# First layer's 4-bit codes: from 32-bit words packed by ScalarE to byte planes read by VectorE

## The chip, the cores and the metric

One Trainium2 chip; the program runs on all 8 of its cores, each with its own inputs for x. A core has TensorE (PE; PEld is its weight loads), VectorE (DVE), ScalarE (ACT), GpSimd (POOL) and SyncE (SP), which here issues every DMA. Each engine runs its own instructions in order and waits on semaphores for the others. The metric is the device time of the slowest core, in microseconds.

## The reference, cut to what matters

Two layers over x of (4, 512, 256). Each is x + attention(norm(x)) * silu(ffn(norm(x))). Only layer 0's feed-forward network concerns us: three matrices (gate, up, down) of 4-bit codes, each with one scale for 32 inputs:

```python
low = W_packed & 15
high = W_packed >> 4 & 15
idx = jnp.stack([low, high], axis=-1).reshape(N, -1)
vals = NVFP4_LUT[idx]
vals = vals.reshape(N, K // block, block) * scales[:, :, None]
...
inter = gelu * up
out = jnp.einsum('tn,hn->th', inter, Wd)
```

W_packed comes as int32, though only its lowest byte holds codes. A code is three bits of magnitude and one of sign. Layer 0's attention has 16 heads of 16, causal. Layer 1 (attention, then a mixture of experts) is not touched.

## The kernel before, in words

Two cores share one of the four sequences. In layer 0 each computes the whole sequence of 512 positions; in layer 1 its own 256.

**Codes to weights.** A matrix lies in SBUF as 128 partitions x 2048 codes of 32 bits (`fp4.codes`, in the profile fp_codes). It is worked off in two halves of 1024 columns, so there are six units: units 0, 1, 2 are the first halves of gate, up and down, units 3, 4, 5 the second halves (`UNITS`). A unit takes these steps:

1. SP loads it, 512 KB (`load_codes`, L439). One of two semaphores is used in turn, so a load waits until the one two units earlier has landed.
2. ScalarE packs it: every fourth byte, made a 16-bit number (`unit_pack`, L819, fp_packed; two buffers).
3. VectorE makes the bits of a 16-bit float out of it (`unit_bits`): for each of the two codes of a byte, one tensor_scalar that masks and shifts the magnitude (L949) and one for the sign (L950), 128x1024 each; then one OR over both, 128x2048 (L952). `code` and `sign` are single buffers, so it first waits until the products of the unit before are done (`w_done`).
4. Four products (`unit_weights`, L378): for each code of a byte, the bits times the high and times the low part of the scales. The results are the 16-bit high and low parts of the weights, b_wffn (gate, up) or b_wdown (down). Unit 0's are made by GpSimd, all others by VectorE.

The scales go through DRAM: split into a high and a low part, written as rows (L481), and read back spread over the partitions (`spread_scales`, L448).

**The loop.** After normalisation, projections and four heads' row maxima comes a loop of 19 steps, s = 0 to 18, the same on every engine; the order in it is written by hand. In step s the kernel is at head h = s - 1 of the attention and at chunk f = s - 2 of the network's 16 hidden chunks.

- TensorE: the head's scores with keys as rows (L624, L630), the hidden products of gate and of up (L86, b_wffn), scores of a later head for its maxima (`maxima_scores`, L598), the weighted values (L650), the down product (L86, b_wdown). `maxima_scores(m)` waits until VectorE has read the maxima of head m - 1, since both use the same three PSUM banks.
- ScalarE: exponentials of the head (L889), the high half of the hidden chunk before (L895), GELU's square (L900), then a pack if the step has one, the high half of the head's probabilities (`probs_hi`, L407), GELU's tanh (L920).
- GpSimd: the low half of the hidden chunk before (L395), then the low half of the head's probabilities, which needs `probs_hi` (L566). Both subtract the high half from the 32-bit value in SBUF.
- VectorE: GELU's cubic argument (L1057, needs the square), row maxima of a later head out of PSUM (L961; in step 2 of two heads, 5 and 6), the rest of GELU (L1071, needs the tanh; L1079), the outputs of a pair of heads, then bits and products of a unit if the step has one.

Where the units stand is set by `late_units`: bits and the first two products of units 2, 3, 4, 5 come at the end of VectorE's steps 1, 4, 6, 8, the last two products a step later. Units 0 and 1 come ahead of the loop, unit 1's products in step 1. ScalarE packs unit 2 in step 1, and units 3, 4, 5 in steps 2, 5, 7:

```python
for u in late_units(s - 1):
    if u + 1 < len(UNITS):
        unit_pack(u + 1)
...
if 0 <= h < P_HI_ON_ACT:
    probs_hi(act, h)
```

SP's order around it: x, scales, the weights of q and k, codes of unit 0, weights of v, the rows of scales, spread scales 0, other weights, codes 1, spread 1, codes 2, then moves of the attention, and from unit 3 on codes and scales in turn.

## Time and profile before

| what | value |
|---|---|
| time, median of 3 runs | 359.79 us (359.02 to 360.69) |
| span of the profiled execution, slowest core (core 2) | 358.6 us |
| spans of the 8 cores | 352.1 to 358.6 us |
| busy of the span: TensorE, VectorE, ScalarE, GpSimd | 87%, 80%, 58%, 50% |
| load of a unit's codes | 512 KB, six times, median 8.8 us from issue to landing |
| layer 0 | up to about 172 us; its loop about 34 to 161 us |

The span runs from the first to the last instruction of the core; a run's time also holds what lies around it. In a timeline a row gives the start, the duration, the engine, the line, the operation, output <- input, the shape, how many were merged, and in brackets the idle time of the engine just before it with what ended it. Names are those of the program with buffer numbers left out, and b_ stands for the prefix of layer 0, fp_ for that of the codes' buffers: b_g is any of GELU's four buffers, b_nm the row maxima, b_ex the exponentials, b_pT the probabilities in halves, b_hT the hidden chunk in halves, bank a PSUM bank.

### The profile page before, as it was taken

What the parts mean: (1) busy time and instruction counts of PE and PEld (TensorE: products, weight loads), DVE (VectorE), ACT (ScalarE), POOL (GpSimd) and SP (SyncE); (2) the same over time, 40 slices, a digit from 0 to 9 for tenths busy, and PEclk for the clock granted to TensorE, in tenths of its full rate; (3) what the DMA queues carried; (4) which work ended last, traced back from release to release, by engine and by line L of the source; (5) the groups of instructions that cost most, each with busy time, mean ns of one, the idle gap of its engine ahead of it and who ended that gap; (6) DMA issues with size and microseconds to landing.
All of it is one profiled execution on the core that took longest, in us unless ns stands there. A gap on an engine that the chain in (4) does not pass through costs nothing. (4 is left out here: it accounts for less than half of the span.)

```text
span 358.6 us, 7342 instructions; the slowest of 8 cores (352.1 to 358.6 us)
## 1 busy us (share of the span) xinstructions
PE 310.8 (87%) x2757; PEld 209.5 (58%) x2757; DVE 286.6 (80%) x648; ACT 208.1 (58%) x370; POOL 179.9 (50%) x119
## 2 busy tenths in 40 slices
PE   5697759999799879999978997897999888898994
PEld 1243224455445545665557775676878787777883
DVE  5959987999996766788788789999988936759854
ACT  4457634586547657655686675565887835535331
POOL 8582215466544465732257466254577655547100
PEclk9899657999989999999999999899999999989998
DMA  7482595000003012400423421123354350550000
GB/s 205 113 174 96 139 226 151 1 4 2 1 2 117 3 60 60 121 1 2 122 95 114 108 72 58 62 60 96 88 142 134 96 161 25 174 177 18 0 2 29
DMA packets 16071, 29.69 MB, mean 83 GB/s; under 512 B 2850, under 2 KB 10532, under 8 KB 16036
## 3 DMA queue, kind: packets, MB, share of 16 engines
q1 hardware_dynamic: 16036, 29.22, 29.7%
q8 instruction: 22, 0.36, 0.5%
q14 instruction: 13, 0.11, 0.1%
HBM read 27.94 MB, written 1.25 MB: 81 GB/s over the span
## 5 line engine op out<-in xcount | busy, mean ns | idle before, releaser
L566 POOL TENSOR_TENSOR b_pT<-b_ex,b_pT 128x1280 f16<-128x1280 f32 x16 | 42.0, 2625 | 28.5 <-ACT b_pT L407 28.5
L86 PE MATMUL bank<-s_xT,b_wffn 128*128 128x512 f16 x192 | 50.9, 408 | 4.0 <-DVE b_g L1071 4.0
L1224 POOL TENSOR_TENSOR s_w<-s_stage_pieces,s_w 128x1600 f16<-128x1600 f32 (+2 forms) x13 | 39.9, 3068 | 17.7 <-ACT s_w L1215 17.1
L1343 POOL TENSOR_TENSOR a_pn<-a_ex,a_pn 128x768 f16<-128x768 f32 x16 | 26.4, 1650 | 43.1 <-DVE a_pn L1621 43.1
L889 ACT ACTIVATE b_ex<-bank 128x512 f32<-128x512 f32 (+1 forms) x48 | 21.8, 527 | 32.8 <-PE bank L630 32.7
L395 POOL TENSOR_TENSOR b_hT<-b_gp,b_hT 128x512 f16<-128x512 f32 x15 | 20.4, 1362 | 35.3 <-ACT b_hT L895 35.3
L86 PE MATMUL bank<-s_xo,s_w 128*128 128x256 f16 x300 | 35.7, 275 | 0.0
L86 PEld LDWEIGHTS bank<-s_xT,b_wffn 128*128 128x128 f16 x192 | 17.8, 103 | 24.7 <-DVE b_g L1071 5.1
L86 PEld LDWEIGHTS bank<-s_xo,s_w 128*128 128x128 f16 x300 | 29.6, 99 | 3.8
L961 DVE CUSTOM_DVE_ANT_0 b_masked<-bank,b_causal 128x512 bf16<-128x512 f32 (+1 forms) x64 | 27.4, 485 | 2.4 <-PE bank L598 2.4
L86 PE MATMUL bank<-b_wdown,b_hT 128*128 128x256 f16 x192 | 24.4, 278 | 2.6 <-POOL b_hT L395 2.3
L86 PE MATMUL bank<-s_wv,s_xT 128*128 128x128 f16 x384 | 24.1, 219 | 0.0
L86 PE MATMUL bank<-s_xT,s_wqk 128*128 128x512 f16 x96 | 23.3, 379 | 0.8 <-PEq L427 0.8
L86 PE MATMUL bank<-s_w,m_hT 128*128 128x256 f16 x150 | 19.5, 284 | 4.9 <-DVE m_hT L1836 4.8
L1215 ACT ACTIVATE s_w<-s_stage_pieces 128x1600 f16<-128x1600 f32 (+2 forms) x13 | 18.6, 1427 | 8.5 <-DMA s_stage_pieces<-in_w 8.5
L1521 ACT ACTIVATE a_ex<-a_ex,a_nbias 128x512 f32<-128x512 f32 (+1 forms) x32 | 19.6, 613 | 5.2 <-DVE a_nbias L1606 4.6
L86 PEld LDWEIGHTS bank<-s_wv,s_xT 128*128 128x128 f16 x384 | 22.2, 98 | 0.2
L86 PEld LDWEIGHTS bank<-b_wdown,b_hT 128*128 128x128 f16 x192 | 17.9, 100 | 6.2 <-POOL b_hT L395 3.5
L598 PE MATMUL bank<-b_ks,b_qs 48*128 48x512 f16 (+1 forms) x64 | 13.4, 323 | 7.7 <-DVE b_nm L961 5.6
L86 PEld LDWEIGHTS bank<-s_w,m_hT 128*128 128x128 f16 x150 | 14.8, 101 | 8.2 <-DVE m_hT L1836 6.0
L86 PE MATMUL bank<-a_pt,a_vv 128*128 128x256 f16 (+1 forms) x192 | 19.3, 252 | 0.0
L1842 DVE SCALAR_TENSOR_TENSOR m_gb<-m_gt,bank 128x512 f32<-128x512 f32 (+1 forms) x13 | 8.6, 664 | 13.3 <-ACT m_gt L1808 13.3
(232 smaller groups left out, 742.8 us busy)
## 6 DMA issues: line engine op xcount, KB each, us to landing
s_stage_pieces<-in_w SPq DMA_DIRECT2D x8, 800.0 KB, 5.4
fp_codes<-in_codes SPq DMA_DIRECT2D x6, 512.0 KB, 8.8
s_stage_pieces<-in_w SPq DMA_DIRECT2D x4, 768.0 KB, 5.7
b_stage<-in_wqk SPq DMA_DIRECT2D x4, 512.0 KB, 4.2
s_stage_pieces<-in_wo SPq DMA_DIRECT2D x4, 512.0 KB, 4.2
s_stage_pieces<-in_wqk SPq DMA_DIRECT2D x4, 512.0 KB, 5.5
fp_scale_hi<-scale_rows_hi SPq DMA_DIRECT2D x6, 256.0 KB
fp_scale_lo<-scale_rows_lo SPq DMA_DIRECT2D x6, 256.0 KB
```

Of the source, the lines that this page charges most:

```text
L86: mm = pe.matmul(out, lhs[c][a], rhs[c][b], start=start and c == 0 and i == 0, stop=stop and c == n - 1 and i == 2, skip_group_check=True)
L395: eng.tensor_tensor(hT[:, s % 2, 1, :], gp[:, :], hT[:, s % 2, 0, :], ALU.subtract).then_inc(h_lo, 1)
L566: pool.tensor_tensor(pT[:, h % 2, 1, :], ex[:, h % 2, :], pT[:, h % 2, 0, :], ALU.subtract).then_inc(p_lo, 1)
L598: mm = pe.matmul(X[b][:, col:col + w], q[:, i * P:(i + 1) * P], k[:, 0:w], start=True, stop=True, skip_group_check=True)
L889: act.activation(ex[:, h % 2, c0:c1], X[b][:, 0:c1 - c0], ACT.Exp).then_inc(exp_done, 1)
L961: ins = dve.tensor_tensor_reduce(out=masked[:, b * T + col:b * T + col + w], in0=X[b][:, col:col + w], in1=causal[:, T - w:T], scale=-1.0, ...
L1215: act.activation(hi, full, ACT.Copy).then_inc(self.hi_done, 1)
L1224: eng.tensor_tensor(lo, full, hi, ALU.subtract).then_inc(self.lo_done, 1)
L1343: pool.tensor_tensor(pn[:, n % 2, 1, :], ex[:, n % 2, :], pn[:, n % 2, 0, :], ALU.subtract).then_inc(pn_lo, 1)
L1521: act.activation(s, s, ACT.Exp, bias=nbias[:, n % 2, i:i + 1], scale=-1.0, accum_out=rsum[:, n % 2, i:i + 1]).then_inc(exp_done, 1)
L1842: dve.scalar_tensor_tensor(out=gb[:, par, 0:w], in0=gt[:, par, 0:w], scalar=1.0, in1=GB[par][:, 0:w], op0=ALU.add, op1=ALU.mult).then_inc( ...
```

## The change

The host lays the codes out as four planes of bytes, and the kernel loads only the plane of the lowest byte: 256 KB for a whole matrix in one DMA, three in all, each with its own semaphore, all issued early. The bytes lie in SBUF as 16-bit words (`fp4.words`, fp_words), 512 words for a half; the host's order of the columns is such that the low bytes of a half's words are its first 512 codes and the high bytes its last 512. ScalarE's packs are gone. VectorE's `unit_bits` reads the words straight away: for each of two codes in a byte, for each of two bytes in a word, one tensor_scalar for the magnitude and one for the sign, 128x512 each, with masks and shifts from the table `PLACES` (one of them shifts to the right). So there are eight in place of four; the OR and the products stay.

```diff
+PLACES = ((((0x0007, 9), (0x0008, 12)), ((0x0700, 1), (0x0800, 4))),
+          (((0x0070, 5), (0x0080, 8)), ((0x7000, -3), (0x8000, 0))))
...
-                def load_codes(u):
-                    m, half = UNITS[u]
-                    cols = slice(half * HALF0, (half + 1) * HALF0)
-                    if u >= LOADS:
-                        sp.wait_ge(codes_loaded[u % LOADS], 16 * (u // LOADS))
-                    sp.dma_start(fp4.codes[m][:, cols], A[f"codes{m}"][:, cols]).then_inc(codes_loaded[u % LOADS], 16)
+                def load_codes(m):
+                    sp.dma_start(fp4.words[m][:, :, :].rearrange("p h w -> p (h w)").bitcast(U8),
+                                 A[f"codes{m}"][0]).then_inc(codes_loaded[m], 16)
...
-                def unit_pack(u):
-                    m, half = UNITS[u]
-                    act.wait_ge(codes_loaded[u % LOADS], 16 * (u // LOADS + 1))
-                    if u >= 2:
-                        act.wait_ge(code_ready, u - 1)
-                    act.activation(fp4.packed[:, u % 2, :],
-                                   fp4.codes[m][:, half * HALF0:(half + 1) * HALF0].bitcast(U8)[:, 0:4 * HALF0:4],
-                                   ACT.Copy).then_inc(pack_done, 1)
...
-                    for u in late_units(s - 1):
-                        if u + 1 < len(UNITS):
-                            unit_pack(u + 1)
...
-                    byte = fp4.packed[:, u % 2, :]
-                    dve.wait_ge(pack_done, u + 1)
+                    m, half = UNITS[u]
+                    word = fp4.words[m][:, half, :]
+                    dve.wait_ge(codes_loaded[m], 16)
                     if u:
                         dve.wait_ge(w_done, 4 * u)
-                    for nib, (mask, up, sign, top) in enumerate(((0x07, 9, 0x08, 12), (0x70, 5, 0x80, 8))):
-                        done(dve.tensor_scalar(fp4.code[:, nib, :], byte, mask, up, ALU.bitwise_and, ALU.logical_shift_left))
-                        done(dve.tensor_scalar(fp4.sign[:, nib, :], byte, sign, top, ALU.bitwise_and, ALU.logical_shift_left))
+                    for nib, in_bytes in enumerate(PLACES):
+                        for b, places in enumerate(in_bytes):
+                            for part, (mask, up) in zip((fp4.code, fp4.sign), places):
+                                out = part[:, nib, b * WORDS:(b + 1) * WORDS]
+                                done(dve.tensor_scalar(out, word, mask, abs(up), ALU.bitwise_and,
+                                                       ALU.logical_shift_left if up >= 0 else ALU.logical_shift_right))
```

ScalarE in step 2, from the last exponential of head 1 to the first of head 2; before:

```order
L889 ACTIVATE b_ex<-bank 128x256
L900 ACTIVATE b_g<-bank 128x512
L819 ACTIVATE fp_packed<-fp_codes 128x1024
L407 ACTIVATE b_pT<-b_ex 128x1280
L920 ACTIVATE b_g<-b_g 128x512
L889 ACTIVATE b_ex<-bank 128x512 x2
```

And now:

```order
L881 ACTIVATE b_ex<-bank 128x256
L892 ACTIVATE b_g<-bank 128x512
L414 ACTIVATE b_pT<-b_ex 128x1280
L907 ACTIVATE b_g<-b_g 128x512
L881 ACTIVATE b_ex<-bank 128x512 x2
```

The copy into the probabilities' high half (b_pT) follows the square directly. Steps 5 and 7 change in the same way.

SP at the start, from the weights of v (in the profile b_ex, whose memory they use) to the spread scales of unit 0; before:

```order
L439 DMA fp_codes<-in_codes 128x1024
L478 DMA b_ex<-in_wqkv 128x2x256
L481 DMA scale_rows_hi<-fp_each_hi 128x3x128
L481 DMA scale_rows_lo<-fp_each_lo 128x3x128
L448 DMA fp_scale_hi<-scale_rows_hi 128x1x1024
L448 DMA fp_scale_lo<-scale_rows_lo 128x1x1024
```

And now:

```order
L442 DMA fp_words<-in_codes 128x2048
L482 DMA b_ex<-in_wqkv 128x2x256
L442 DMA fp_words<-in_codes 128x2048 x2
L487 DMA scale_rows_hi<-fp_each_hi 128x3x128
L487 DMA scale_rows_lo<-fp_each_lo 128x3x128
L452 DMA fp_scale_hi<-scale_rows_hi 128x1x1024
L452 DMA fp_scale_lo<-scale_rows_lo 128x1x1024
```

The codes of the second and third matrix stand ahead of the rows of scales; the five later loads of codes are gone from the queue.

## Rows read from the trace of the kernel before

**Rows 1.** Spans of the cores: the slowest one, and its mean granted TensorE clock.

```profile
core 2: 358.6 us, clock 0.948
```

**Rows 2.** Timeline of core 2, ScalarE: start, duration, operation, idle time and its releaser.

```profile
50.18 1.06 ACT L819 ACTIVATE fp_packed<-fp_codes 128x1024 uint16<-128x1024 uint8 x1 [7.11 <-DMA fp_codes<-in_codes]
```

**Rows 3.** Timeline of core 2, VectorE, steps 1 to 3.

```profile
38.73 3.09 DVE L378 TENSOR_TENSOR b_wffn<-fp_code,fp_scale_hi 128x1024 f16<-128x1024 f16 x1
...
41.75 0.68 DVE L378 TENSOR_TENSOR b_wffn<-fp_code,fp_scale_lo 128x1024 f16<-128x1024 f16 x1
...
43.73 0.43 DVE L949 TENSOR_SCALAR fp_code<-fp_packed 128x1024 uint16<-128x1024 uint16 x1
...
44.08 0.42 DVE L950 TENSOR_SCALAR fp_sign<-fp_packed 128x1024 uint16<-128x1024 uint16 x1
...
45.20 1.23 DVE L952 TENSOR_TENSOR fp_code<-fp_code,fp_sign 128x2048 uint16<-128x2048 uint16 x1
...
47.67 0.68 DVE L1057 SCALAR_TENSOR_TENSOR b_g<-b_g,bank 128x512 f32<-128x512 f32 x1
...
52.95 0.69 DVE L1071 SCALAR_TENSOR_TENSOR b_g<-b_g,bank 128x512 f32<-128x512 f32 x1 [1.31 <-ACT b_g L920]
...
58.67 0.69 DVE L1057 SCALAR_TENSOR_TENSOR b_g<-b_g,bank 128x512 f32<-128x512 f32 x1 [2.43 <-ACT b_g L900]
```

**Rows 4.** Timeline of core 2, GpSimd, steps 1 and 2.

```profile
38.66 2.61 POOL L566 TENSOR_TENSOR b_pT<-b_ex,b_pT 128x1280 f16<-128x1280 f32 x1 [9.17 <-ACT b_pT L407]
...
52.48 2.62 POOL L566 TENSOR_TENSOR b_pT<-b_ex,b_pT 128x1280 f16<-128x1280 f32 x1 [11.20 <-ACT b_pT L407]
```

**Rows 5.** Timeline of core 2, TensorE, steps 2 and 3.

```profile
49.21 1.31 PE L598 MATMUL bank<-b_ks,b_qs 48*128 48x512 f16 x4 [5.59 <-DVE b_nm L961]
...
50.46 2.74 PE L86 MATMUL bank<-s_xT,b_wffn 128*128 128x512 f16 x6
...
53.66 1.24 PE L624 MATMUL bank<-b_qs,b_ks 50*128 50x512 f16 x4
...
58.88 1.47 PE L86 MATMUL bank<-s_xT,b_wffn 128*128 128x512 f16 x6
```

**Rows 6.** Timeline of core 5, the same stretch: ScalarE and TensorE.

```profile
49.16 1.06 ACT L819 ACTIVATE fp_packed<-fp_codes 128x1024 uint16<-128x1024 uint8 x1 [7.77 <-DMA fp_codes<-in_codes]
...
53.65 1.12 PE L624 MATMUL bank<-b_qs,b_ks 50*128 50x512 f16 x4
```

**Rows 7.** Timeline of core 2, step 7: GpSimd, ScalarE, VectorE and TensorE.

```profile
85.31 1.64 POOL L395 TENSOR_TENSOR b_hT<-b_gp,b_hT 128x512 f16<-128x512 f32 x1 [1.93 <-ACT b_hT L895]
...
85.52 1.08 ACT L819 ACTIVATE fp_packed<-fp_codes 128x1024 uint16<-128x1024 uint8 x1
...
85.97 1.53 DVE L378 TENSOR_TENSOR b_wffn<-fp_code,fp_scale_hi 128x1024 f16<-128x1024 f16 x1
...
86.46 1.29 ACT L407 ACTIVATE b_pT<-b_ex 128x1280 f16<-128x1280 f32 x1
...
87.42 0.68 DVE L378 TENSOR_TENSOR b_wffn<-fp_code,fp_scale_lo 128x1024 f16<-128x1024 f16 x1
...
87.83 2.73 POOL L566 TENSOR_TENSOR b_pT<-b_ex,b_pT 128x1280 f16<-128x1280 f32 x1 [0.89 <-ACT b_pT L407]
...
89.36 0.39 PE L624 MATMUL bank<-b_qs,b_ks 50*128 50x512 f16 x1 [0.85 <-DVE b_nm L961]
```

**Rows 8.** Timeline of core 2, VectorE's waits behind four of the units.

```profile
19.22 0.69 DVE L1025 SCALAR_TENSOR_TENSOR b_raw<-bank,b_raw 128x512 f16<-128x512 f32 x1 [1.22 <-ACT b_raw L846]
...
37.08 0.69 DVE L961 CUSTOM_DVE_ANT_0 b_masked<-bank,b_causal 128x512 bf16<-128x512 f32 x1 [0.41 <-PE bank L598]
...
76.09 0.69 DVE L1071 SCALAR_TENSOR_TENSOR b_g<-b_g,bank 128x512 f32<-128x512 f32 x1 [0.16 <-ACT b_g L920]
...
110.30 0.69 DVE L1057 SCALAR_TENSOR_TENSOR b_g<-b_g,bank 128x512 f32<-128x512 f32 x1 [1.50 <-ACT b_g L900]
```

**Rows 9.** Timeline of core 2, GpSimd's first product of unit 0.

```profile
19.46 2.12 POOL L378 TENSOR_TENSOR b_wffn<-fp_code,fp_scale_hi 128x1024 f16<-128x1024 f16 x1 [4.91 <-DMA fp_scale_lo<-scale_rows_lo]
```

More of the change, by code:

```diff
@@ L234 @@
 LOADS = 2
+WORDS = HALF0 // 2
+PLACES = ((((0x0007, 9), (0x0008, 12)), ((0x0700, 1), (0x0800, 4))),
+          (((0x0070, 5), (0x0080, 8)), ((0x7000, -3), (0x8000, 0))))
 class Fp4Buffers:
@@ L241, in __init__ @@
         sb = lambda n, s, d: ctx.enter_context(nc.sbuf_tensor("fp4_" + n, s, d))
-        self.codes = [sb(f"codes{m}", [P, MLP], I32) for m in range(3)]
+        self.words = [sb(f"words{m}", [P, 2, WORDS], U16) for m in range(3)]
         self.scales = [[sb(f"scale_{n}{m}", [P, MLP], dt) for m in range(3)] for n, dt in (("hi", BF16), ("lo", F16))]
-        self.packed = sb("packed", [P, 2, HALF0], U16)
         self.code, self.sign = sb("code", [P, 2, HALF0], U16), sb("sign", [P, 2, HALF0], U16)
@@ L315, in layer0 @@
             sem(n) for n in ("qk_loaded", "vo_loaded", "biases_loaded", "other_loaded", "constants_made"))
-        codes_loaded = [sem(f"codes_loaded{u}") for u in range(LOADS)]
+        codes_loaded = [sem(f"codes_loaded{m}") for m in range(3)]
         scales_loaded = [sem(f"scales_loaded{u}") for u in range(LOADS)]
         each_loaded, each_split, each_out = sem("each_loaded"), [sem(f"each_part{a}") for a in range(2)], sem("each_out")
-        pack_done, bits, code_ready, w_done = sem("packed"), sem("bits"), sem("code_ready"), sem("w_done")
+        bits, code_ready, w_done = sem("bits"), sem("code_ready"), sem("w_done")
         qkvo_hi, qkvo_lo = sem("qkvo_hi"), sem("qkvo_lo")
@@ L478, in _ @@
                 sp.dma_start(qst[:, :, 2 * D:3 * D], w0[:, :, 2 * D:3 * D]).then_inc(vo_loaded, 16)
+                for m in (1, 2):
+                    load_codes(m)
                 for a, part in enumerate((fp4.each_hi, fp4.each_lo)):
@@ L486, in _ @@
                 sp.dma_start(bost, A["bo0"]).then_inc(other, 16)
-                load_codes(1)
                 spread_scales(1)
-                load_codes(2)
                 for i in range(2):
@@ L499, in _ @@
                 for u in range(3, len(UNITS)):
-                    load_codes(u)
                     spread_scales(u)
@@ L836, in _ @@
                 ln.copy_out(act, 0)
-                unit_pack(0)
                 act.wait_ge(vo_loaded, 16)
@@ L867, in _ @@
                 projected_hi(3)
-                unit_pack(1)
                 projected_hi(4)
@@ L913, in _ @@
                         probs_hi(act, h)
-                    if s == 1:
-                        unit_pack(2)
                     if 0 <= f < NCH0:
@@ L1891, in fp4 @@
             s = scales.T[:, order]
-        return c.reshape(P, MLP), s.reshape(P, P)
+        c = c.reshape(P, 2, 2, HALF0 // 2).transpose(0, 1, 3, 2).reshape(P, MLP)
+        byte_planes = np.ascontiguousarray(c.astype("<i4")).view(np.uint8).reshape(P, MLP, 4).transpose(2, 0, 1)
+        return byte_planes, s.reshape(P, P)
     host = {}
```

## The prediction, made before the run

> **What bounds the kernel now.** I read the spans of the cores first: the profiled execution's slowest core needs 358.6 us [rows 1]; the median of the runs is 359.79, so 1.2 us lie around the span. All sums below are made on that span and end with + 1.2. The chain that ended last has only the last five microseconds of layer 1 in it and tells nothing here, so I read the stretch that the change touches, the steps s = 1 to 8 of layer 0's loop (37 to 111 us), in order of time, engine by engine.
>
> ScalarE first, because it holds the most striking row: in step 2 it stands still for 7.11 us, until 50.18, for the codes of unit 3; then it packs them for 1.06 us [rows 2]. The change takes this wait away. The question is who needs ScalarE there. VectorE works without a gap from 37.08 to 51.64: four products of unit 1 from 38.73, the bits of unit 2 from 43.73, two of its products, one step of GELU at 47.67, then the row maxima of heads 5 and 6. Only at the end of that does it wait 1.31 us for ScalarE's tanh [rows 3, 8]. TensorE waits 5.59 us, until 49.21, and the one it waits for is VectorE's maxima; from there it runs on through the hidden product (50.46) to the scores of head 2 (53.66) [rows 5]. So TensorE takes its pace in step 2 from VectorE, not from ScalarE. A second core shows it: on core 5 the pack began at 49.16, 1.02 us earlier, and its TensorE still reached the scores of head 2 at 53.65 [rows 6], within 0.01 us of core 2. The stall is long, but nothing that ends late waits for it. In step 3 VectorE in turn waits 2.43 us for a square that follows TensorE [rows 3], so even its 1.31 us would come back as a longer wait there.
>
> One more thing is in these rows. VectorE's first product of unit 1 took 3.09 us, the next 0.68 [rows 3]. In the first one's time GpSimd ran a subtraction of probabilities, 38.66 to 41.27 [rows 4], and the product ended 0.55 us after it. The same in step 7: GpSimd's subtraction ended at 86.95, and the product that had begun at 85.97 ended at 87.50, after 1.53 us [rows 7]. So a VectorE operation of this kind, begun while GpSimd works in SBUF, waits until GpSimd's instruction is over. GpSimd waits too, but only for the operation in progress: it issued at 85.31, got in between two VectorE operations, and its op took 1.64 us.
>
> **The change part by part.**
>
> *The packs.* Six packs of 1.05 us leave ScalarE. Those of units 0, 1 and 2 stand ahead of waits for TensorE and give nothing. Those of units 3, 4 and 5 stand in steps 2, 5 and 7 right ahead of the copy that makes the high half of a head's probabilities, and GpSimd's subtraction follows that copy. Their going moves the subtraction forward; what this meets is the main term.
>
> *Step 2.* ScalarE was free at 43.07 (50.18 less 7.11). It now copies head 1 at once, 1.3 us [rows 7], and GpSimd can start its 2.62 us [rows 4] at about 44.4 instead of 52.48. In the kernel before VectorE had the memory to itself there, because ScalarE stood still. Now GpSimd gets in at the next boundary between two VectorE operations and the bits of unit 2, begun at 43.73, stop until it is through. Price by the nearest row: 3.09 - 0.68 = 2.41 us [rows 3]. Bounds: 0, if GpSimd should not stop operations of this form; 2.62, the whole subtraction. I take 2.4: that row is the same GpSimd instruction against the same VectorE line, a few us earlier. It lies on the path: VectorE has no gap up to the maxima that TensorE waits 5.59 us for. What is late next is TensorE's hidden product, then step 3 as a whole. **+2.4.**
>
> *Step 7.* The pack of unit 5 began at 85.52, the copy behind it at 86.46; the copy would now begin 0.9 us earlier and end near 86.85. GpSimd's previous subtraction ends at 86.95, so the next can be asked for at once, not at 87.83. VectorE's second product began at 87.42 [rows 7]. In the kernel before that product came first by 0.4 us; now GpSimd asks 0.5 us ahead of it, the first product ends near 87.5, GpSimd goes next, and the second product waits out its 2.6 us. Price again 2.4 (bounds 0 and 2.62). On the path: TensorE's next scores, at 89.36, already wait 0.85 us for VectorE [rows 7]. **+2.4.** In step 5 the copy is earlier too, but the VectorE operations in that time read PSUM, and such a one is not held: GELU's at 52.95 lasted 0.69 us [rows 3] in the midst of GpSimd's 52.48 to 55.10 [rows 4]. It costs 0.
>
> *The bits.* Four operations of 128x1024 become eight of 128x512. The wide ones last 0.42 to 0.43 and start 0.35 apart [rows 3]. Bounds for a half one: 0.17 (half) and 0.35 (no less than now), that is 0 to +1.4 us a unit. A price between: 128x2048 took 1.23 and 128x1024 took 0.68 [rows 3], so the part that does not shrink with the width is 0.13 of a duration; (0.42 - 0.13) / 2 + 0.13 = 0.28, less the 0.08 by which neighbours overlap, is 0.20 from start to start. Eight times that is 1.6 against four times 0.34, 1.35: +0.25 a unit. The Trainium skill (VectorE: DVE Perf Modes, "The DRAIN you can't avoid") says that the next operation does not start before the pipe of the last is empty, and puts the fixed part of one at about 150 cycles of 0.96 GHz. By that page an estimate is (150 + 128) / 0.96 = 0.29 us for each short one and 0.42 for each wide one, +0.63 a unit, and the sum would come to 366.0. The trace does not bear that out for the wide ones, which start before the last has ended.
>
> Where the 0.25 lies: unit 0 ahead of a wait of 1.22 us, unit 1 ahead of one of 0.41 for TensorE, unit 5 ahead of one of 1.50 [rows 8]; nothing, as long as these waits stand, and 0.25 each without them. Unit 3 comes ahead of a wait of 0.16 for a tanh that the missing pack of step 5 makes earlier: +0.1. Units 2 and 4 lie in VectorE's unbroken stretches: **+0.5**. Together **+0.6**.
>
> *The loads.* Three of 256 KB in place of six of 512 KB, all early. The codes of matrices 1 and 2 now stand in SP's queue ahead of the two writes of the scale rows and of the scales that are spread from them: 768 KB of codes there in place of 512. GpSimd's first product waits for the scales until 19.46 [rows 9]; its four of 2.12 end at 28, and the first to need them is VectorE's bits of unit 1, which must begin 0.41 + 4 x 0.34 + 1.23, some 3 us, ahead of 37.08: 6 us of cover. Later SP no longer waits for codes, and spreads and maxima can only go out earlier. Zero; should the scales come more than 6 us late, the excess would count.
>
> **Sum:** 358.6 + 2.4 + 2.4 + 0.6 = 364.0, and + 1.2 = **365.2 us**, 1.5% slower. The profile's own spread between cores doesn't matter to this: all eight show the same order of these instructions.
>
> **The rivals.**
>
> *One collision only* (step 2, while in step 7 the second product still slips in first, the order there being decided by half a microsecond): 365.2 - 2.4 = 362.8. For it: 0.4 us is all that separated them before. Against: the pack is worth twice that.
>
> *No collision:* GpSimd waits for VectorE's whole run of short operations instead of getting in between. Then only the bits are left: 360.4, at the most optimistic price of the bits 359.8; within the 0.5% (358.0 to 361.6) that a measurement of this kernel can tell from no change. Against it stands the 1.64 us row in step 7, where GpSimd did get in between.
>
> *Faster, the stall was on the path.* TensorE's 5.59 us in step 2 would then be put down to the wrong engine, and really wait for ScalarE, in a chain from the pack to the scores. It decides if TensorE in step 2 needs the probabilities or the tanh rather than the maxima. Then those 5.6 us come off and VectorE's extra work is hidden: 358.6 - 5.6 + 0.6 + 1.2 = 354.8. For it: 7.11 us is the longest idle time of ScalarE there. Against: the code makes TensorE wait there for the maxima of head 5 and for exponentials of step 2's beginning, which ScalarE had made before the stall; and cores 2 and 5.
>
> **How the numbers follow.** Both collisions 66%, one 14%, none 12%, faster 8%. The likeliest gives 365.2. Its upper end: bits of units 2 and 4 at the bound add 2.3, 367.5; TensorE idles longer in step 7, and at the half clock the same hidden product took 2.74 against 1.47 us [rows 5], 1.3 more, once, gives 366.5; I put the end at 368.0. The lower end reaches to one collision with bits at no cost, 362.2, and a GpSimd instruction that VectorE meets only halfway, 361.5. That holds the first two cases, 80%. Slower by over 0.5%: 0.80; within: 0.12; faster: 0.08.
>
> **What would show it.** Step 2: GpSimd's subtraction for head 1 near 44.5, one VectorE operation among unit 2's bits or products lasting about 2.6 us longer, the scores that began at 49.21 near 52, and no wait of ScalarE for codes. Step 7: the second product of unit 4 lasting about 3 us. The short bits starting 0.20 apart. From step 9 on every interval as before. I am wrong if the maxima of step 2 come no later than before, if TensorE's wait in step 2 shrinks, or if the time after step 9 moves by itself.

## The result, and the profile after

The changed kernel takes 368.56 us (median of 6, 366.77 to 370.99), the kernel before 360.24 (median of 6): a ratio of 1.0236, with a 95% interval of 1.0189 to 1.0284. It is slower by 8.3 us, in the direction of the forecast, but by 3 us more than its 5.4, and just outside its range.

Where a comparison below gives undisturbed spans, it is the median span of all cores with a mean granted clock of 0.93 or more, since in some executions, of the kernel before as well, pairs of cores ran below that and 10 to 30 us late. On this measure the kernel before takes 355.9 us (270 spans, between 354.6 and 356.7 beside the various runs) and the changed one 363.3 (48 spans).

Spans of the profiled execution first ([rows 1] of before); a run's time lies 1.8 us above its slowest core here:

```profile
core 0: 367.7 us, clock 0.932
core 1: 364.4 us, clock 0.947
core 2: 359.3 us, clock 0.955
...
core 4: 357.9 us, clock 0.957
```

The changed kernel, step 2, core 0: first ScalarE, GpSimd and VectorE in the timeline, then TensorE.

```profile
42.99 1.26 ACT L414 ACTIVATE b_pT<-b_ex 128x1280 f16<-128x1280 f32 x1
...
44.33 2.77 POOL L569 TENSOR_TENSOR b_pT<-b_ex,b_pT 128x1280 f16<-128x1280 f32 x1 [3.04 <-ACT b_pT L414]
...
44.16 0.29 DVE L940 TENSOR_SCALAR fp_code<-fp_words 128x512 uint16<-128x512 uint16 x1
44.36 0.29 DVE L940 TENSOR_SCALAR fp_sign<-fp_words 128x512 uint16<-128x512 uint16 x1
44.56 2.69 DVE L940 TENSOR_SCALAR fp_code<-fp_words 128x512 uint16<-128x512 uint16 x1
47.17 0.28 DVE L940 TENSOR_SCALAR fp_sign<-fp_words 128x512 uint16<-128x512 uint16 x1
...
50.36 0.68 DVE L1048 SCALAR_TENSOR_TENSOR b_g<-b_g,bank 128x512 f32<-128x512 f32 x1
...
51.91 1.31 PE L601 MATMUL bank<-b_ks,b_qs 48*128 48x512 f16 x4 [8.27 <-DVE b_nm L952]
...
57.93 2.34 PE L86 MATMUL bank<-s_xT,b_wffn 128*128 128x512 f16 x5
```

The answer to [rows 2 to 5] is as forecast. ScalarE copies head 1 at 42.99 without a stall, GpSimd starts at 44.33 instead of 52.48, and one short VectorE operation, 0.29 us wide elsewhere, lasts 2.69, until GpSimd is through. The scores that TensorE began at 49.21 begin at 51.91. The pause before them is 8.27 us here and 8.3 to 10.5 on all the cores; before, it was 5.59 on core 2 and 5.4 to 7.8 on all. The last line was in the forecast only as an upper end of the range: six microseconds after the pause the hidden products still run at half speed (2.34 us for five; at the full clock six took 1.47, [rows 5]).

Step 7 ([rows 7] of before), same core, GpSimd, VectorE and TensorE:

```profile
92.10 3.36 POOL L569 TENSOR_TENSOR b_pT<-b_ex,b_pT 128x1280 f16<-128x1280 f32 x1 [0.19 <-ACT b_pT L414]
...
90.94 2.07 DVE L943 TENSOR_TENSOR fp_code<-fp_code,fp_sign 128x2048 uint16<-128x2048 uint16 x1
93.03 2.98 DVE L385 TENSOR_TENSOR b_wffn<-fp_code,fp_scale_hi 128x1024 f16<-128x1024 f16 x1
95.94 0.68 DVE L385 TENSOR_TENSOR b_wffn<-fp_code,fp_scale_lo 128x1024 f16<-128x1024 f16 x1
...
97.88 1.51 PE L627 MATMUL bank<-b_qs,b_ks 50*128 50x512 f16 x4 [3.99 <-DVE b_nm L952]
...
99.93 2.74 PE L86 MATMUL bank<-s_xT,b_wffn 128*128 128x512 f16 x6
```

The second collision is there as well: on this core the hidden chunk's subtraction holds the OR (2.07 for 1.22) and the probabilities' subtraction the first product (2.98); on core 2 they hold the first (1.53) and the second product (3.09), as forecast. TensorE waits 3.99 us instead of 0.85, and its next hidden product again runs at half speed.

And this I did not forecast: step 5 on core 0, GpSimd's subtraction of the hidden chunk and VectorE's two products of unit 3; under them the same on core 2.

```profile
77.25 1.16 POOL L402 TENSOR_TENSOR b_hT<-b_gp,b_hT 128x512 f16<-128x512 f32 x1 [3.43 <-ACT b_hT L887]
...
76.68 0.69 DVE L385 TENSOR_TENSOR b_wffn<-fp_code,fp_scale_hi 128x1024 f16<-128x1024 f16 x1
77.29 1.67 DVE L385 TENSOR_TENSOR b_wffn<-fp_code,fp_scale_lo 128x1024 f16<-128x1024 f16 x1
```

```profile
75.43 1.55 POOL L402 TENSOR_TENSOR b_hT<-b_gp,b_hT 128x512 f16<-128x512 f32 x1 [3.81 <-ACT b_hT L887]
...
74.67 0.69 DVE L385 TENSOR_TENSOR b_wffn<-fp_code,fp_scale_hi 128x1024 f16<-128x1024 f16 x1
75.28 0.68 DVE L385 TENSOR_TENSOR b_wffn<-fp_code,fp_scale_lo 128x1024 f16<-128x1024 f16 x1
```

On core 0 GpSimd begins 0.04 us ahead of the second product, which then takes 1.67 us; on core 2 the product begins 0.15 us ahead of GpSimd's row, and it is GpSimd that needs longer. A third collision, decided by 0.2 us between the two cores. Step 6 repeats it (84.02, 1.65). The same happens once more with unit 5, to which the forecast gave nothing; on core 0:

```profile
111.03 1.29 POOL L402 TENSOR_TENSOR b_hT<-b_gp,b_hT 128x512 f16<-128x512 f32 x1 [3.27 <-ACT b_hT L887]
...
111.22 1.65 DVE L385 TENSOR_TENSOR b_wdown<-fp_code,fp_scale_lo 128x1024 f16<-128x1024 f16 x1
```

It repeats at 117.93 (1.65).

To see where all the time went I take the start of GELU's cubic operation (L1057 before, L1048 after) as the mark of a step. The first number is its start in step 2, the others are the intervals from one step to the next; all are means over the eight cores of one profiled execution. The two lowest rows split the difference: held is the time by which VectorE's operations ran longer than the shortest of their line and shape, idle is VectorE's idle time; in the first column both count from 30 us on, in the last they are the sum up to step 17.

| kernel | step 2 at | to 3 | to 4 | to 5 | to 6 | to 7 | to 8 | to 9 | to 10 | to 11 | to 12 | step 17 at |
|---|---|---|---|---|---|---|---|---|---|---|---|---|
| before | 48.53 | 9.86 | 7.51 | 7.78 | 6.11 | 8.40 | 7.20 | 8.14 | 6.07 | 6.13 | 7.21 | 154.08 |
| after | 51.16 | 10.47 | 7.36 | 8.71 | 6.43 | 11.03 | 7.12 | 9.15 | 6.32 | 5.71 | 6.85 | 161.44 |
| difference | 2.63 | 0.61 | -0.15 | 0.93 | 0.32 | 2.63 | -0.08 | 1.01 | 0.25 | -0.42 | -0.36 | 7.36 |
| of it held | 2.38 | -0.47 | 0.01 | 0.82 | 0.61 | 2.33 | -0.02 | 0.90 | 0.49 | 0.00 | 0.01 | 7.06 |
| of it idle | -0.13 | 1.15 | 0.31 | -0.10 | -0.22 | 0.00 | 0.00 | -0.16 | -0.20 | -0.37 | -0.28 | 0.00 |

So up to step 17 held operations make up 7.06 of the 7.36 us: the two collisions that were forecast 4.71, unit 3 (to steps 5 and 6) 1.43, unit 5 (to steps 9 and 10) 1.39, less 0.47 in step 3, where before, the subtraction of head 1 held the last products of unit 2. The other 0.3 us are more work, the short operations. The longer idle time to steps 3 and 4, while TensorE's clock is still low, comes back in the later steps.

Core by core these intervals take few values. To step 3 they are 11.0 us on five cores after (0, 1, 3, 5, 7) and 9.5 to 9.7 on the others; before, 11.0 on one. To step 5 they are 9.0 to 9.3 on those five, 7.8 on the others. To step 9 they are 9.1 to 10.2 on six cores after, 9.3 on two before. After, it is held operations that make this interval long on cores 0, 1, 3 and 7 (1.3 to 1.6 us, at the full clock), idle time on cores 5 and 6 and on the two before.

The slowest core, 0, does not leave the loop last: its step 17 stands at 162.81, that of cores 1, 3 and 5 at 163.55 to 163.90. It needs 204.9 us from there to its end, those three 200.9; before, the slowest, core 2, needed 203.8, the others 199.4 to 201.3. Between the two slowest cores lie 9.1 us, 8.0 of them up to step 17. The cores of one execution also lie further apart than before (357.9 to 367.7 against 352.1 to 358.6). So the time of the slowest grew by about 1 us more than the mean; why is open.

### The profile page after: what moved, and what is told of

It reads as the page before. It is cut to its first block and busy times, and to the rows that moved or that the text cites. A ratio compares the mean times of both kernels' runs of the same rounds, so it can differ in the third digit from the quotient of the medians.

```text
span 367.7 us, 7353 instructions; the slowest of 8 cores (357.9 to 367.7 us)
## 1 busy us (share of the span) xinstructions
PE 315.9 (86%) x2757; PEld 211.0 (57%) x2757; DVE 296.7 (81%) x672; ACT 202.6 (55%) x364; POOL 181.0 (49%) x119
## 5 line engine op out<-in xcount | busy, mean ns | idle before, releaser
L86 PE MATMUL bank<-s_xT,b_wffn 128*128 128x512 f16 x192 | 52.8, 419 | 1.6 <-DVE b_g L1062 1.5
L569 POOL TENSOR_TENSOR b_pT<-b_ex,b_pT 128x1280 f16<-128x1280 f32 x16 | 43.2, 2700 | 18.8 <-ACT b_pT L414 18.8
L86 PE MATMUL bank<-s_xo,s_w 128*128 128x256 f16 x300 | 36.7, 280 | 0.0
L86 PE MATMUL bank<-s_w,m_hT 128*128 128x256 f16 x150 | 18.6, 275 | 4.8 <-DVE m_hT L1827 4.7
L627 PE MATMUL bank<-b_qs,b_ks 50*128 50x512 f16 (+1 forms) x64 | 14.4, 328 | 5.5 <-DVE b_nm L952 4.8
```

Source lines behind the costliest of these rows:

```text
L86: mm = pe.matmul(out, lhs[c][a], rhs[c][b], start=start and c == 0 and i == 0, stop=stop and c == n - 1 and i == 2, skip_group_check=True)
L569: pool.tensor_tensor(pT[:, h % 2, 1, :], ex[:, h % 2, :], pT[:, h % 2, 0, :], ALU.subtract).then_inc(p_lo, 1)
L627: pe.matmul(X[b][:, col:col + w], ks[first:first + ROWS, row, kb * P:(kb + 1) * P], qs[first:first + ROWS, row, kb * P:T], start=n == 0, s ...
```

## Experiments

### Taking the collisions away

In these, ScalarE runs GELU's tanh ahead of the copy of the probabilities' high half, in step 2, in step 7 or in both. GpSimd's subtraction then stands behind VectorE's cubic step, that is behind the unit's products.

```diff
-                    if 0 <= h < P_HI_ON_ACT:
+                    if 0 <= h < P_HI_ON_ACT and s not in TANH_FIRST:
                         probs_hi(act, h)
                     if 0 <= f < NCH0:
...
                         act.activation(gt, ga, ACT.Tanh, scale=GELU_K * GELU_C).then_inc(gt_r, 1)
+                    if 0 <= h < P_HI_ON_ACT and s in TANH_FIRST:
+                        probs_hi(act, h)
```

Step 2 alone:

> The changed kernel, but in step 2 ScalarE runs GELU's tanh ahead of the copy that makes head 1's high half, so that GpSimd's subtraction cannot start before VectorE has done its cubic step. Theory (GpSimd's subtraction stops VectorE's bits, and the longer pause of TensorE then keeps its clock low): the 2.6 us operation among unit 2's bits becomes a short one, the maxima that TensorE waits for end some 2.5 to 3 us sooner, the half clock ends sooner, and of the 8.3 us that the change cost 3 to 5 go: 363.5 to 365.5. Rival (the order on ScalarE is irrelevant, VectorE lost the time to its eight short operations): no change, 368.6. Rival (the held subtraction is the next to be waited for): 367 or more.

Step 7 alone:

> The changed kernel with the same swap in step 7 alone. Theory: GpSimd's subtraction of head 6 falls behind the two products of unit 4, so the second product takes 0.7 us in place of 3.1, TensorE's 3.3 to 4.0 us of waiting shrink to about 1, and its next hidden product runs at the full clock (1.47 in place of 2.45 to 2.74 us): 3 to 4.5 us off, 364 to 365.5. Rival (time lost by the short operations): 368.6. Rival (only the order is moved, another VectorE operation meets the subtraction): 368.

Both, and the last of three repeats of it:

> The changed kernel with the swap in steps 2 and 7. Theory: both collisions go, what is left of the change is the 0.5 us of eight short operations in units 2 and 4: 360.5, within 0.5% of the kernel before. Rival (a third cause, for example the loads' new place at the start or the clock by itself): 362.5 or more. Rival (the 7 us stall of ScalarE was worth something and only the collisions hid it): 357 or less.

> The changed kernel with tanh ahead of the high half in steps 2 and 7, once more for a ratio on undisturbed cores. Theory: 1.00 to 1.006 of the kernel before. Rival (half clock and the collisions of steps 5 and 6 stay by themselves): 1.008 or more.

Measured, undisturbed spans: step 2 alone 358.65 us (30), step 7 alone 359.75 (20; 361.25 with the four spans at a clock between 0.92 and 0.93 counted in), both 357.0 (130 in four runs), against 363.3 for the change and 355.9 before. Of the 7.4 us by these medians, 4.65 go with the first collision alone, 2.05 to 3.55 with the second alone, and 6.3 with both. By the mean start of step 17 in one profiled execution of each, 3.8 of 7.36 go with the first alone (157.67), 3.0 with the second alone (158.47), 5.5 with both (155.94, in the last run). The last run's ratio is 1.0014 of the kernel before (0.9968 to 1.0059). The longer half clock and the further collisions go with them for the most part, though neither was touched: to step 5 the mean interval is 8.13 with both taken away (after 8.71, before 7.78), to step 9 8.39 (9.15, 8.14). Not all is as before: to step 10 it is 6.79 (before 6.07), and two of the eight cores still have 9.0 to 9.2 to step 5. But the rival with a third, independent cause (1.008 or more) falls, and with it the new places and sizes of the loads, which are in this kernel too. Step 2 in that kernel, core 0, VectorE, ScalarE and GpSimd:

```profile
43.88 0.29 DVE L943 TENSOR_SCALAR fp_code<-fp_words 128x512 uint16<-128x512 uint16 x1
44.09 0.29 DVE L943 TENSOR_SCALAR fp_sign<-fp_words 128x512 uint16<-128x512 uint16 x1
...
47.28 0.68 DVE L1051 SCALAR_TENSOR_TENSOR b_g<-b_g,bank 128x512 f32<-128x512 f32 x1
...
47.99 0.63 ACT L908 ACTIVATE b_g<-b_g 128x512 f32<-128x512 f32 x1 [6.29 <-DVE b_g L1051]
48.53 1.25 ACT L415 ACTIVATE b_pT<-b_ex 128x1280 f16<-128x1280 f32 x1
...
49.86 2.61 POOL L570 TENSOR_TENSOR b_pT<-b_ex,b_pT 128x1280 f16<-128x1280 f32 x1 [9.25 <-ACT b_pT L415]
```

None of unit 2's operations here is held: eight starts 0.20 to 0.21 apart. ScalarE stands idle for 6.29 us again, this time for VectorE, and step 2 stands at 48.84 in the mean (before 48.53).

### One part of the change alone

The kernel before with the codes of unit 3 loaded early, so that only the stall goes:

```diff
                 load_codes(2)
+                load_codes(3)
...
                 for u in range(3, len(UNITS)):
-                    load_codes(u)
+                    if u > 3:
+                        load_codes(u)
```

> The kernel before with one move: the codes of unit 3 are loaded directly behind those of unit 2, so that ScalarE does not stall for them in step 2; packs, 32-bit words and wide operations stay. Theory (the stall kept GpSimd out of VectorE's way): the stall goes, the subtraction of head 1 starts near 45.5 us, one of VectorE's operations on unit 2 lasts 2.4 us longer, the maxima of step 2 come 2.4 us later, and with the longer half clock the kernel is slower by 2.4 to 5: 362.5 to 365. Rival (the stall was on the path): 355 or less. Rival (neither): 360.

Only eight of its spans are undisturbed; their median is 357.8 us, 2.65 over that of the kernel before beside it (355.15, 16 spans). Step 2 of core 6, ScalarE, GpSimd, VectorE and TensorE, shows what happens; the intervals of this core from step 3 to step 17 are those of the kernel before:

```profile
42.81 1.05 ACT L821 ACTIVATE fp_packed<-fp_codes 128x1024 uint16<-128x1024 uint8 x1
43.75 1.26 ACT L407 ACTIVATE b_pT<-b_ex 128x1280 f16<-128x1280 f32 x1
...
45.09 2.72 POOL L568 TENSOR_TENSOR b_pT<-b_ex,b_pT 128x1280 f16<-128x1280 f32 x1 [3.29 <-ACT b_pT L407]
...
45.27 2.83 DVE L952 TENSOR_SCALAR fp_sign<-fp_packed 128x1024 uint16<-128x1024 uint16 x1
...
52.14 1.31 PE L600 MATMUL bank<-b_ks,b_qs 48*128 48x512 f16 x4 [8.69 <-DVE b_nm L963]
```

A wait of 7 us is gone, and from the first of unit 2's bits (44.25) to TensorE's scores 7.89 us pass, where before it were 5.48 (43.73 to 49.21, [rows 3, 5]): 2.41 more, all of it in the held operation (2.83 for 0.42). The rival "the stall was on the path" falls: the stall was what kept GpSimd out of VectorE's way.

The kernel before with each bits operation cut in two:

```diff
+                        for b in range(2):
+                            c = slice(b * (HALF0 // 2), (b + 1) * (HALF0 // 2))
+                            done(dve.tensor_scalar(fp4.code[:, nib, c], byte[:, c], mask, up, ALU.bitwise_and, ALU.logical_shift_left))
+                            done(dve.tensor_scalar(fp4.sign[:, nib, c], byte[:, c], sign, top, ALU.bitwise_and, ALU.logical_shift_left))
```

> The kernel before with one move: each of the four operations on the bits of a unit is cut into two of 128x512; packs, loads and order stay. Theory: 0.25 us a unit, of which units 2 and 4 lie on the path, and no collision of its own in step 2 and step 7: VectorE's cubic step of step 2 stands 0.25 us later, and the kernel takes 0.5 to 1 us more, 360.7 to 361.2. Rival (by the Trainium skill's page VectorE: DVE Perf Modes, section The DRAIN you can't avoid: 0.63 us more a unit): 361.5 to 362, the short operations 0.29 us apart. Rival (the longer bits alone tip the order of GpSimd's subtractions in steps 5 to 8): 2 to 4 us more.

Ratio 1.0026 (0.9978 to 1.0073): the 0.5 to 1 us forecast lie inside, and the interval can't tell them from nothing. The rival with starts 0.29 us apart falls by the trace: they are 0.20 to 0.21 apart. Step 2 stands at 48.80 (before 48.53) and the interval to step 7 is 8.97 (8.40); of the latter 0.3 come from one core, core 2, whose interval was 11.1 (the others 8.7): there unit 4's second product is held (89.91, 3.09), though the packs stand. That core had met the half clock to step 3 (11.0), and the third collision stands there too: VectorE's second product of unit 3 and GpSimd's subtraction in step 5.

```profile
73.38 1.29 POOL L395 TENSOR_TENSOR b_hT<-b_gp,b_hT 128x512 f16<-128x512 f32 x1 [3.27 <-ACT b_hT L895]
...
73.57 1.64 DVE L378 TENSOR_TENSOR b_wffn<-fp_code,fp_scale_lo 128x1024 f16<-128x1024 f16 x1
```

Before, core 2 had that half clock too (11.0), and its interval to step 5 was 8.1; here it is 9.3, and 9.0 to 9.3 on the five cores of the change. Two more cores with wide operations had it, 0 and 1 of the run with the early codes (up to step 17 they run as the kernel before does, like its core 6): 11.0 to step 3, 7.8 and 8.0 to step 5. With short operations and GpSimd free to start, all 22 undisturbed cores that needed 11.0 to step 3 (in the profiles of this run, the change, the swaps and the products of zeros below) need 9.0 to 9.3 to step 5. So the third collision takes both, the later step 3 and the 0.25 us that the short operations add.

### The clock

The changed kernel, in which TensorE adds products of zeros to a bank of the down product while it waits:

```diff
+                def keep_busy(at, when, n):
+                    if at == when:
+                        zeros4 = zeros[:, :].rearrange("p (a q) -> p a q", a=1).broadcast_to([P, NT, P])
+                        for _ in range(n):
+                            pe.matmul(FB[0][:, :].rearrange("p (a q) -> p a q", a=NT), zeros[:, :], zeros4, start=False, stop=False,
+                                      skip_group_check=True)
...
+                    keep_busy(s, 7, 10)
                     if 0 <= h < H0 and not late:
                         key_scores(h)
...
                     for m in maxima_heads(s):
+                        keep_busy(m, 6, 16)
                         maxima_scores(m)
```

> The changed kernel, collisions left as they are, but TensorE fills its pause with products of zeros that are added to a bank of the down product: 16 of 128x512 in step 2 ahead of the scores of head 6, 10 in step 7 ahead of the scores of head 6 with keys as rows. Results are the same. Theory (part of the cost is the half clock that follows the pause): the stretch at half clock after step 2 and after step 7 gets shorter, the six products that took 2.74 us take nearer 1.47, and 1.5 to 3.5 us come off: 365 to 367. Rival (the collisions alone are the cost, the clock does not matter as TensorE has slack): 368.6. Rival (the fills themselves get in the way where the clock stays low, 16 x 0.43 = 6.9 us of the 8.3 us pause): 369 or more.

Undisturbed spans: 360.2 us (16). But not for the reason given. The ten products of step 7 stood a step ahead of the pause, which is at the start of step 8; they made TensorE late, with it ScalarE's copy and GpSimd's subtraction, and on core 0 that subtraction began at 89.25, when VectorE's second product (88.64, 0.69 us) was as good as done. The interval to step 7 fell from 11.03 to 8.54 (four undisturbed cores): a collision taken away by accident. Of the clock it says nothing. With the products in both pauses, `keep_busy(m, 6, 22)` and `keep_busy(s, 8, 14)`:

> The changed kernel with its collisions, where TensorE fills both pauses with products of zeros: 22 ahead of the scores of head 6 in step 2, and 14 at the beginning of step 8, where the pause of 3.3 to 4.0 us stands in the trace (in the run before they stood a step too early, ahead of the pause). Theory (the half clock behind the pauses is 1 to 3 us of the cost): interval from step 2's to step 3's cubic step 9.3 to 9.8 us on all cores in place of 11.0 on five, from step 8's to step 9's 7.8 in place of 9.5; the collisions in step 2 and step 7 stay as they are (step 7's interval 11.0); 365 to 366.5. Rival (the clock has no share): as the changed kernel, 368.6. Rival (the fills run over where the clock is low as the pause begins): 22 x 0.45 = 9.9 us, 1 us more on such cores.

Ratio 1.0127 (1.0034 to 1.0220), 366.0 us. It looks like the 2.5 us expected, but the reason is not in the trace: to step 3 the mean interval is 10.68 (after 10.47), to step 9 9.13 (9.15), step 17 stands at 162.56 (161.44), and the median span of the cores is 362.6 (363.3). Only the slowest core of the profiled execution is less slow (364.9 against 367.7). The windows of core 4 (us, busy time of the five engines, granted clock, share of DMA, GB/s) show why:

```profile
44.00:48.00 4.00, 4.00 (x20) 1.76 (x18) 4.00 (x3) 0.60 (x1) 2.85 (x1) 1.00 0.99 201
48.00:52.00 4.00, 0.30 (x2) 0.00 (x0) 3.83 (x12) 0.00 (x0) 0.00 (x0) 1.00 0.53 146
52.00:56.00 4.00, 2.03 (x6) 0.61 (x7) 4.00 (x17) 0.63 (x1) 0.00 (x0) 0.66 0.47 141
56.00:60.00 4.00, 4.00 (x34) 2.12 (x33) 2.85 (x8) 0.06 (x1) 0.00 (x0) 0.50 0.30 101
```

The clock stays at its upper level (2.4 GHz) through the products (to 48.3) and most of the rest of the pause, and falls to the lower (1.2 GHz) at 53.3, just before the scores begin at 53.97. The stretch at half clock was moved, not removed. Here are the windows of the changed kernel without the products, core 0:

```profile
44.00:48.00 4.00, 0.00 (x0) 0.00 (x0) 3.97 (x9) 0.25 (x1) 2.77 (x1) 0.50 0.79 154
...
56.00:60.00 4.00, 4.00 (x29) 1.91 (x26) 1.82 (x3) 1.88 (x4) 0.07 (x1) 0.50 0.01 3
60.00:64.00 4.00, 4.00 (x12) 1.25 (x11) 2.60 (x10) 2.27 (x3) 2.52 (x2) 0.50 0.01 4
```

Twelve microseconds after the work began again (51.91) the clock is still at half. In the kernel before it was at half as well when this pause ended, on every core; core 1:

```profile
52.00:56.00 4.00, 4.00 (x35) 1.91 (x33) 2.29 (x9) 2.18 (x3) 2.26 (x1) 0.55 1.00 213
56.00:60.00 4.00, 4.00 (x41) 2.04 (x39) 3.04 (x6) 3.94 (x7) 1.84 (x3) 1.00 0.60 167
```

Before, the clock was back 4.3 to 5.6 us after the scores had begun on seven cores, 9.4 on core 2. After, it was back at 4.7 to 5.1 us on cores 2, 4 and 6, and at 9.5 to 13.5 on the other five, the ones that need 11.0 us to step 3. What this costs was not measured by itself. VectorE's idle time, where it would show directly, is 1.15 us longer to step 3 and nothing in the sum up to step 17. That it also shifts the steps behind it, so that units 3 and 5 meet GpSimd, fits the cores on which they do, but is argued.

### The third collision

The changed kernel, in which GpSimd's subtraction of the hidden chunk waits in steps 5 and 6 for VectorE's two products:

```diff
                     if 0 <= f - 1 < NCH0 - 1:
+                        if s in (5, 6):
+                            pool.wait_ge(w_done, 4 * 3 + 2 * (s - 4))
                         hidden_lo(pool, f - 1)
```

> The changed kernel with its collisions in step 2 and step 7, in which GpSimd waits before its subtraction of the hidden chunk in steps 5 and 6 until VectorE's two products of unit 3 that stand there are done. Theory (a third collision, in steps 5 and 6, on cores whose step 3 ran at the half clock): the intervals of 9.2 and 6.7 us that five of the eight cores show become 7.8 and 6.2, those of the others stay; about 2 us less on the slowest cores: 366.5. Rival (the intervals are long because TensorE or ScalarE is late there, not for GpSimd): 368.6.

The intervals do what was expected: to step 5 7.97 in the mean, 8.0 to 8.3 on the four cores with 11.0 to step 3; to step 6 6.16. The time does not: 1.0220 (1.0153 to 1.0287), against 1.0236. The median span is 362.3 us (363.3 for the change), a difference that the kernel before also shows from one set of runs to the next. The 1.0 us gained stands against 0.6 more to step 9 (9.76; 9.7 to 10.3 on seven cores), where the clock is at half up to 104 to 108 us and VectorE idles 1.3 to 1.8 us, and 0.3 more to step 4, which lies ahead of the waits put in and so is scatter. That the third collision exists and hangs on GpSimd is shown; that it was worth 1 us of the time is not.

### GpSimd always behind VectorE's products

GpSimd waits for VectorE's products wherever a unit stands: the subtraction of head 0 in step 1 for the first two of unit 2, that of the hidden chunk in steps 5 to 10 for the two of that step.

```diff
+                def products_first(s):
+                    for u in late_units(s):
+                        if s == 1:
+                            pool.wait_ge(w_done, 4 * u + 2)
+                    for u in late_units(s - 1):
+                        if s > 2:
+                            pool.wait_ge(w_done, 4 * u + 2)
+                    for u in late_units(s - 2):
+                        if s > 3:
+                            pool.wait_ge(w_done, 4 * u + 4)
...
+                        products_first(s)
                         hidden_lo(pool, f - 1)
                     if 0 <= h < H0:
+                        if s == 1:
+                            products_first(s)
```

> The changed kernel, in which GpSimd waits before its subtractions until VectorE has done the products of the unit that stands there: in step 1 the subtraction of head 0 until the first two products of unit 2, in steps 5 to 10 the subtraction of the hidden chunk until that step's products of units 3, 4 and 5. Nothing else is changed. Theory (a subtraction of GpSimd costs VectorE its whole length, while nobody waits for it within 2 us): all collisions go, those of the kernel before too (2.4 us in step 1, 0.8 in step 7, 1.0 in step 8), less 0.5 for the short operations: 356 to 357, faster than both kernels. Rival (the subtraction that is put off is waited for by TensorE's down product or weighted values): 360 or more.

> The changed kernel with GpSimd waiting for VectorE's products in steps 1 and 5 to 10, once more for a ratio on undisturbed cores. Theory: 0.988 to 0.995 of the kernel before. Rival: 0.998 to 1.005.

358.29 us where the kernel before took 362.43 in the same runs: a ratio of 0.9898 (0.9840 to 0.9957), 1% faster than the kernel before. Undisturbed spans in three runs: 353.6, 352.35 and 354.7 us (24, 14 and 32) beside 355.15, 354.55 and 356.65 of the kernel before. Step 2 now stands at 46.18 in the mean (before 48.53), the interval to step 7 is 7.90 (8.40). Core 0, VectorE and GpSimd:

```profile
43.08 1.22 DVE L958 TENSOR_TENSOR fp_code<-fp_code,fp_sign 128x2048 uint16<-128x2048 uint16 x1
44.33 0.69 DVE L385 TENSOR_TENSOR b_wdown<-fp_code,fp_scale_hi 128x1024 f16<-128x1024 f16 x1
44.94 0.69 DVE L385 TENSOR_TENSOR b_wdown<-fp_code,fp_scale_lo 128x1024 f16<-128x1024 f16 x1
45.54 0.68 DVE L1063 SCALAR_TENSOR_TENSOR b_g<-b_g,bank 128x512 f32<-128x512 f32 x1
...
45.71 2.61 POOL L584 TENSOR_TENSOR b_pT<-b_ex,b_pT 128x1280 f16<-128x1280 f32 x1 [15.82 <-DVE b_wdown L385]
```

GpSimd stands idle for 15.82 us, and TensorE waits for one of its subtractions once, 0.3 us, as in the kernel before; VectorE's operations that read PSUM run on beside it.

The same waits in the kernel before, twice:

> The same waits of GpSimd in the kernel before (packs by ScalarE, codes in 32-bit words). Theory: step 7 and step 8 gain 1.8 us as above; in step 2 VectorE is ready 2.4 us sooner, but now ScalarE's stall for the codes of unit 3 is what it meets: VectorE's next GELU step waits until about 53 as before, and at most 1.6 us of the 2.4 are kept: 357 to 358.5, so that the change is worth up to 1 us once the collisions are out of the way. Rival (the stall never matters): 356, the same as the gated changed kernel or less, as four wide operations are cheaper than eight short ones.

> The kernel before with the same waits of GpSimd. Theory (with the collisions gone, the stall of ScalarE for codes takes part of the gain in step 2 on cores where the codes come late, and wide operations give 0.5 to 1 us back): 0.99 to 0.998, 357 to 360, the same as the gated changed kernel within 1 us. Rival (the stall still costs nothing): 0.985, 354.5. Rival (the stall is now on the path on most cores): 1.0.

Undisturbed spans: 354.1 and 353.85 us (24 and 18), where the gated changed kernel in the same runs took 353.6 and 352.35 (24 and 14). So with these collisions gone in both, the change itself is worth 0.5 to 1.5 us, by few spans. The trace of the first run, core 2, shows where; ScalarE, VectorE and TensorE:

```profile
52.17 1.06 ACT L834 ACTIVATE fp_packed<-fp_codes 128x1024 uint16<-128x1024 uint8 x1 [9.01 <-DMA fp_codes<-in_codes]
...
54.94 0.69 DVE L1086 SCALAR_TENSOR_TENSOR b_g<-b_g,bank 128x512 f32<-128x512 f32 x1 [3.95 <-ACT b_g L935]
...
55.69 2.11 PE L86 MATMUL bank<-s_xT,b_wffn 128*128 128x512 f16 x6 [1.63 <-DVE b_g L1086]
```

With VectorE ready sooner, the stall is waited for: VectorE's wait for the tanh, 1.31 us before [rows 3], is 3.95, and TensorE waits 1.63 for VectorE. Behind it the late copy also lets GpSimd in at the last products of unit 2 (1.30 and 1.63 us for 0.69). Core 4 shows the same. To step 3 these two need 12.1 us, of the other undisturbed cores one 11.0 and one 9.5; how much of the 12.1 is the stall and how much the half clock, which lies in the same interval, was not measured. So on such cores the stall costs nothing only as long as the collision of step 1 makes VectorE late.

## Why the prediction was right, and where it was wrong

- **What bounds step 2** (VectorE, not the stall): right for the kernel before, and shown by the run that takes the stall alone away. It holds only with the collision of step 1 in place: without it, the stall is on the path on some cores.
- **Step 2, +2.4 and 0.25 for the bits of unit 2:** measured 2.63 in the mean of the cores, 2.38 of it held. GpSimd's start (44.33, forecast 44.4) and the held operation (2.69) are as forecast.
- **Step 7, +2.4 and 0.25 for unit 4:** measured 2.63, 2.33 of it held. On core 0 it is another product than the one named, at the same price.
- **The bits:** starts 0.20 to 0.21 us apart, as estimated from the widths. The estimate of 0.29 by the Trainium skill (VectorE: DVE Perf Modes, "The DRAIN you can't avoid") is not borne out where nothing waits in between; the section adds, "A next op that is not held starts earlier", and these do, 0.20 us apart at a duration of 0.29. **The loads:** nothing; GpSimd's first product begins at 19.9 to 21.1 us on the eight cores, before at 19.5 to 22.1.
- **What failed** are two terms of the sum, units 3 and 5. Unit 3 was put at +0.1: "In step 5 the copy is earlier too, but the VectorE operations in that time read PSUM". That looked at the probabilities' subtraction alone. The one that collides in steps 5 and 6 is the hidden chunk's, which the change does not move by itself; the change moved VectorE's products against it, by 0.25 us of short operations and by the later step 3. It measured 1.43 us of held operations in the mean of the cores, most of it in one product of each step. Unit 5 was put at nothing, behind a wait of 1.50, and measured 1.39 in the same way, to steps 9 and 10. Against them stand 0.47 us for the last products of unit 2, held before and not now, which the forecast did not see. Steps 3 to 6 and 8 to 17 together are 7.36 - 2 x 2.63 = 2.1 us in the mean, where the forecast had 0.1. The remaining 0.9 of the 8.3 us lies between the mean of the cores and the slowest one, and is open.
- **The half clock** stood in the upper end of the range, as 1.3 us once. It was there before too; it lasted longer on five cores of eight, and VectorE idled 1.15 us more to step 3 in the mean, which came back later. "From step 9 on every interval as before" is off by -0.5 us in the sum of the intervals.
- **The rivals:** no collision and one collision fall by the trace; "faster, the stall was on the path" by the early codes.

Two more points stay open: what decides on which cores the half clock lasts about five and on which ten to thirteen microseconds, since the cores of one execution, with the same instructions, differ; and how many of the collisions of units 3 and 5 it brings about.

That a VectorE operation and a GpSimd instruction exclude each other is also what the Trainium skill says (SBUF — State Buffer, "Who interferes with whom"): the two share a pair of ports, the one that comes first has it for the whole instruction, and a tensor_scalar can need it as well as an operation with two inputs in SBUF. The trace agrees: 2.69 us for a tensor_scalar of 0.29, 2.98 for a product of 0.68, and 0.68 unchanged for operations with one input in PSUM.

## What to carry to other kernels

An idle engine can be what keeps a shared resource free: before a long wait is taken away, look at which instruction behind it will start earlier, and beside what it will then run. Where GpSimd and VectorE both work in SBUF, count every GpSimd instruction whose start is within a microsecond of a VectorE run on the path, those that the change does not touch too, and let GpSimd wait for VectorE by a semaphore if nobody needs it soon: here that was worth 1% over the kernel before and 2.7% over the changed one (undisturbed spans, 353.65 against 363.3). A forecast that makes one step longer should also ask what the later steps then meet: a shift of a few tenths of a microsecond decided here whether units 3 and 5 were held, 1.4 us each in the mean.

## What was not expected of the hardware

- Products of zeros, 22 of them in 4.9 us at full clock, kept the granted clock up while they ran and for 5 us of pause behind them (core 4); it then fell all the same, just before the work began again.
- In that kernel, core 1, TensorE's second pause was 0.98 us, where it was 3.99 without the products; the clock fell all the same, at 101.1, behind the pause, and was back at 107.9.
- Tenths of a microsecond decide who holds whom: in step 5 GpSimd began 0.04 us ahead of VectorE's product on one core and 0.15 behind it on another, and the product took 1.67 and 0.68 us.
